# Two-layer graph network on one core: the node stage of the first layer rewritten as an unrolled pipeline over blocks

## The diff under test

It takes the node stage apart and replaces it by straight code without loops.

- ScalarE scales `acc` block by block in place of GpSimd, and VectorE adds `acc2` there. All seven quotients and Gelus are done first, in place in `acc`.
- TensorE turns each block once and multiplies it by the weights of all three types in one product of 384 columns (float32). The bias comes from a product of three rows in bf16 parts, the gains from one of nine rows in bf16 parts. The masks of GpSimd and their 21 turns a round are gone.
- VectorE picks the type of each node: three operations a block, each adding one third of the product times a masked gate. The same slot works on the second half of the round before, block by block.
- The last scaling of the second norm is done by ScalarE.
- `X` is turned within the rounds (two rounds later), and ScalarE copies it.
- GpSimd makes the one-hots of the types and the kept part of the old features.
- The bf16 parts of the gains and biases and the masked gates are made by VectorE behind its clearing of `acc`, ahead of the edge loop.

```diff
+    def upto(self, last):
+        self.eng.wait_ge(self.sem, self.base + self.n - last)
...
-            f3, k3, h3 = by_block(fin, SUMW), by_block(kept), by_block(hbuf)
-            with pool.Fori(0, NR) as i:
...
-            link.leave(NR)
+            X3 = by_block(X)
+            def keep_part(i):
+                bs = slice(i * EC, (i + 1) * EC)
+                if i >= 2:
+                    pool.wait_ge(sem("kept_used"), i - 1)
+                g_.tensor_tensor(by_block(kept[i % 2]), X3[:, bs], spread(ungate[:, bs], P), ALU.mult).then_inc(sem("kept_made"), 1)
+            pool.wait_ge(sem("types_loaded"), 16)
+            then(g_.memset(types2_i[:, N:NPAD], 0))
+            g_.tensor_scalar(onehot9, types2_i, tcol, None, ALU.is_equal).then_inc(sem("types_hot"), 1)
+            for i in range(NR):
+                keep_part(i)
...
+            acc3 = by_block(acc, SUMW)
             def gelu(i):
                 act.wait_ge(sem("aggr_made"), i + 1)
-                act.activation(hbuf, aggr, ACT.Gelu).then_inc(sem("gelu_done"), 1)
...
+                h = acc3[:, i * EC:(i + 1) * EC, 0:P]
+                act.activation(h, h, ACT.Gelu).then_inc(sem("gelu_done"), 1)
+            def scale_kept(i):
+                for b in range(i * EC, (i + 1) * EC):
+                    last = copy(acc3[:, b], acc3[:, b], scale=keep[:, b:b + 1])
+                last.then_inc(sem("acc_scaled"), 1)
+            def root(i):
+                m = mv[i % 2][:, 0 if i < NR else 2 * EC:4 * EC if i else 2 * EC][:, 1::2]
+                act.wait_ge(sem("var_made"), i + 1)
+                act.activation(m, m, ACT.Sqrt).then_inc(sem("root_made"), 1)
+            def copy_hT(i):
+                for n in range(2):
+                    lo, hi = n * 512, min(n * 512 + 512, EW)
+                    act.wait_ge(sem("h_turned"), 2 * i + n + 1)
+                    copy(hT[i % 2][:, lo:hi], bank[6 + n][:, 0:hi - lo]).then_inc(sem("hT_copied"), 1)
+            def copy_x1T(i):
+                for n in range(2):
+                    lo, hi = n * 512, min(n * 512 + 512, EW)
+                    act.wait_ge(sem("x1_turned"), 2 * i + n + 1)
+                    copy(aggT[:, i * EW + lo:i * EW + hi], bank[6 + n][:, 0:hi - lo], scale=cols[:, 7:8]).then_inc(sem("agg_begun"), 1)
+            def normalise(i):
+                st = mv[(i + 1) % 2][:, 2 * EC:4 * EC]
+                act.wait_ge(sem("x1_scaled"), i + 1)
+                for b in range(EC):
+                    last = act.activation(X[:, (i * EC + b) * P:(i * EC + b + 1) * P], normed[i % 2][:, b * P:(b + 1) * P],
+                                          ACT.Identity, bias=st[:, 2 * b:2 * b + 1], scale=st[:, 2 * b + 1:2 * b + 2])
+                last.then_inc(sem("x1_made"), 1)
+            act.wait_ge(sem("keep_made"), 1)
+            scale_kept(0)
+            scale_kept(1)
             gelu(0)
-            copy_hmT(0, range(EC))
-            if NR > 1:
...
-                copy(aggT[:, lo:hi], bank[c % 8][:, 0:hi - lo], scale=cols[:, 7:8]).then_inc(sem("agg_begun"), 1)
+            copy_hT(0)
+            for i in range(1, NR):
+                if i + 1 < NR:
+                    scale_kept(i + 1)
+                gelu(i)
+            for i in range(NR + 1):
+                if i + 1 < NR:
+                    copy_hT(i + 1)
+                if i >= 2:
+                    copy_x1T(i - 2)
+                root(i)
+                if i >= 1:
+                    normalise(i - 1)
+            copy_x1T(NR - 1)
...
-            with pe.Fori(0, NR) as i:
-                pe.wait_ge(sem("types_made"), i + 1)
...
-                pe.wait_ge(sem("gains_used"), i + 1)
+            acc3, X3 = by_block(acc, SUMW), by_block(X)
+            def turn_blocks(of, turned_):
                 for j in range(EC):
-                    last = mm(bank[2 + j // 2][:, j % 2 * 256:j % 2 * 256 + 256], types_n[:, j * P:(j + 1) * P],
-                              bias3[:, 4 * P:6 * P], start=True, stop=True)
+                    last = turn(bank[6 + j // FOUR][:, j % FOUR * P:(j % FOUR + 1) * P], of[:, j], ident)
+                    if j % FOUR == FOUR - 1 or j == EC - 1:
+                        last.then_inc(turned_, 1)
+            def turn_h(i):
+                pe.wait_ge(sem("gelu_done"), i + 1)
+                if i >= 1:
+                    pe.wait_ge(sem("hT_copied"), 2 * i)
+                if i >= 4:
+                    pe.wait_ge(sem("agg_begun"), 2 * (i - 3))
+                turn_blocks(acc3[:, i * EC:(i + 1) * EC, 0:P], sem("h_turned"))
+            def turn_x1(i):
+                pe.wait_ge(sem("x1_made"), i + 1)
+                pe.wait_ge(sem("hT_copied"), 2 * min(i + 4, NR))
+                if i + 4 > NR:
+                    pe.wait_ge(sem("agg_begun"), 2 * i)
+                turn_blocks(X3[:, i * EC:(i + 1) * EC], sem("x1_turned"))
+            def transform(i, js):
+                for j in js:
+                    n = i * EC + j
+                    pe.wait_ge(sem("hT_copied"), 2 * i + j // FOUR + 1)
+                    if n >= 2:
+                        pe.wait_ge(sem("trans_used"), n - 1)
+                    o = bank[n % 2][:, 0:3 * P]
+                    mm(o, hT[i % 2][:, j * P:(j + 1) * P], Wa_s, start=True, stop=False)
+                    mm(o, ones3, ba3, start=False, stop=True).then_inc(sem("trans_made"), 1)
+            def make_gains(i):
+                if i >= 1:
+                    pe.wait_ge(sem("gains_used"), i)
+                for j in range(EC):
+                    last = mm(bank[2 + j // 2][:, j % 2 * 256:j % 2 * 256 + 256], onehot9[:, (i * EC + j) * P:(i * EC + j + 1) * P],
+                              gains9, start=True, stop=True)
                 last.then_inc(sem("gains_made"), 1)
-            pe.wait_ge(sem("x1_made"), NR)
...
-            pe.wait_ge(sem("agg_begun"), len(CH))
+            turn_h(0)
+            pe.wait_ge(sem("types_hot"), 1)
+            make_gains(0)
+            for i in range(NR):
+                transform(i, range(0, 2))
+                if i + 1 < NR:
+                    turn_h(i + 1)
+                transform(i, range(2, 5))
+                if i >= 2:
+                    turn_x1(i - 2)
+                transform(i, range(5, EC))
+                if 0 < i:
+                    make_gains(i)
+            turn_x1(NR - 2)
+            turn_x1(NR - 1)
...
+            for t in range(TYPES):
+                v.tensor_tensor(gmask[:, t * NB:(t + 1) * NB], tmask[:, t * NB:(t + 1) * NB], gate, ALU.mult)
+            then(v.tensor_copy(l9_h, late9))
+            then(v.tensor_tensor(l9_rest, late9, l9_h, ALU.subtract))
+            then(v.tensor_copy(l9_m, l9_rest))
+            then(v.tensor_tensor(l9_l, l9_rest, l9_m, ALU.subtract))
+            for to, (lo, hi), one in ((gains9, (0, 2 * P), third), (ba3, (2 * P, 5 * P), [ident[0:3, j:j + 1] for j in range(3)])):
+                n = to.shape[0]
+                then(v.tensor_scalar(to, l9_h[0:n, lo:hi], one[0], None, ALU.mult))
+                then(v.scalar_tensor_tensor(to, l9_m[0:n, lo:hi], one[1], to, ALU.mult, ALU.add))
+                then(v.scalar_tensor_tensor(to, l9_l[0:n, lo:hi], one[2], to, ALU.mult, ALU.add))
+            then(v.memset(ones3, 1.0))
...
+            acc3, acc2_3, X3 = by_block(acc, SUMW), by_block(acc2, AW)[:, :, 0:SUMW], by_block(X)
+            rd = stat[:, 8 * EC:8 * EC + EC * HEADS]
+            rd3 = rd.rearrange("p (b h) -> p b h", h=HEADS)
+            res_st, normed_st = stat[:, 0:6 * EC], weight[:, 0:6 * EC]
             def aggregate(i):
-                rd = stat[:, 8 * EC:8 * EC + EC * HEADS]
-                rd3 = rd.rearrange("p (b h) -> p b h", h=HEADS)
-                dve.wait_ge(sem("fin_made"), i + 1)
-                then(v.tensor_scalar(rd3, f3[:, :, P:SUMW], 1e-16, None, ALU.add))
+                a = acc3[:, i * EC:(i + 1) * EC]
+                dve.wait_ge(sem("acc_scaled"), i + 1)
+                then(v.tensor_tensor(a, a, acc2_3[:, i * EC:(i + 1) * EC], ALU.add))
+                then(v.tensor_scalar(rd3, a[:, :, P:SUMW], 1e-16, None, ALU.add))
                 then(v.reciprocal(rd, rd))
-                then(v.tensor_tensor(a3.rearrange("p b (h d) -> p b h d", d=DK),
-                                     f3[:, :, 0:P].rearrange("p b (h d) -> p b h d", d=DK),
...
-                dve.sem_inc(sem("x1_made"), 1)
+                h = a[:, :, 0:P].rearrange("p b (h d) -> p b h d", d=DK)
+                v.tensor_tensor(h, h, rd3.unsqueeze(3).to_broadcast([P, EC, HEADS, DK]), ALU.mult).then_inc(sem("aggr_made"), 1)
+            def select(i, j, t):
+                n, r = i * EC + j, res[i % 2][:, j * P:(j + 1) * P]
+                if t == 0:
+                    dve.wait_ge(sem("trans_made"), n + 1)
+                return v.scalar_tensor_tensor(r, bank[n % 2][:, t * P:(t + 1) * P], gmask[:, t * NB + n:t * NB + n + 1],
```

(188 more changed lines are left out.)

18 lines of the change are left out of this document (4 added, 14 removed).

## What the kernel has to compute

```python
aggr = segment_sum(msg * alpha, dst)                 # over edges
h = gelu(aggr)
trans_all = einsum('no,top->tnp', h, Wa) + ba[:, None, :]   # 3 node types
trans = trans_all[node_type, arange(n)]
a = sigmoid(skip)[node_type][:, None]
res = trans * a + node_inp * (1.0 - a)
normed = (res - mean(res)) * rsqrt(var(res) + 1e-05)
y = normed * ln_g[node_type] + ln_b[node_type]
x1 = layernorm(x + y)                                # input of the second layer
```

## Baseline

| what | value |
| --- | --- |
| time, median of 3 runs (lowest to highest) | 4205.75 us (4199.42 to 4206.56) |
| the profiled execution: its own time, its span | 4193.92 us, 4192.1 us |
| busy share of the span: TensorE (PE), VectorE (DVE), ScalarE (ACT), GpSimd (POOL) | 77%, 73%, 30%, 42% |
| mean granted clock of TensorE | 0.858 |
| node stage, from VectorE's one-hot of the types to its last norm | 2573.2 to 2796.1 us |

### One profiled run, no edit

The page is one execution under the profiler, slowest core; times in us unless marked ns, Lnnn a source line. Parts: engine busy times, 40 slices in busy tenths (PEclk is TensorE's granted clock), DMA queues, the critical chain, the costliest instruction groups (busy, mean ns, idle before and its releaser), DMA issues.

```text
span 4192.1 us, 88403 instructions
## 1 busy us (share of the span) xinstructions
PE 3209.4 (77%) x21793; PEld 2205.5 (53%) x21794; DVE 3059.2 (73%) x10669; ACT 1255.4 (30%) x1913; POOL 1773.6 (42%) x1814
## 2 busy tenths in 40 slices
PE   5987888788788888888888844866666666599993
PEld 4764655556556566556655534754434444355551
DVE  3568887777777777777777775779999999733335
ACT  3640111111111111111111110229888988500005
POOL 3026777777777777777777752310000000000000
PEclk9998898888888888887788866559999999899996
DMA  5343333333333333343333400002222222454431
GB/s 149 122 163 89 112 112 112 111 112 112 112 112 112 113 111 112 112 113 112 111 113 111 126 22 4 0 0 107 115 115 107 115 115 115 176 215 202 189 148 31
DMA packets 169363, 465.48 MB, mean 111 GB/s; under 512 B 57023, under 2 KB 90281, under 8 KB 167032
## 3 DMA queue, kind: packets, MB, share of 16 engines
q0 software_dynamic: 82336, 223.26, 18.8%
q1 hardware_dynamic: 80722, 236.06, 14.7%
q10 hardware_dynamic: 6080, 4.19, 0.5%
HBM read 335.70 MB, written 130.13 MB: 111 GB/s over the span
## 4 chain that ended last, share of the span: by engine, by line
PE 27%; POOL 27%; DVE 23%; issue 14%; DMA 3%; DVEq 2%; ACT 2%; ACTq 1%; SPq 1%; POOLq 0%
POOL arena L619 27%; PE psum L1215 11%; DVE arena L1853 11%; PE psum L1200 3%; DVE work L1849 3%; PE psum L956 2%; PE psum L1072 2%; PE psum L1161 2%; PE psum L1024 1%; DVE work L1544 1%; DVE acc L1569 1%; DVEq L381 1%; PE psum L960 1%; PE psum L1154 1%; PE psum L1163 1%
## 5 line engine op out<-in xcount | busy, mean ns | idle before, releaser
L619 POOL DMA_INDIRECT arena<-kvtab,work x1664 | 1592.6, 957 | 728.4 <-issue 504.4
L693 ACT ACTIVATE work<-psum 128x784 f16<-128x784 f32 (+4 forms) x972 | 702.4, 738 | 509.2 <-PE psum L1013 323.5
L1024 PE MATMUL psum<-Qsplit,work 128*128 x5028 | 682.0, 251 | 139.2 <-DVE work L1584 75.8
L1072 PE MATMUL psum<-work 128*128 128x136 f32 x3360 | 716.3, 347 | 46.2 <-DVE acc L1569 30.1
L1200 PE MATMUL psum<-arena,work 128*128 128x392 f16 x2400 | 514.0, 346 | 276.5 <-DVE arena L1853 188.8
L1024 PEld LDWEIGHTS psum<-Qsplit,work 128*128 128x128 bf16 x5028 | 498.1, 100 | 328.7 <-issue 192.3
L1072 PEld LDWEIGHTS psum<-work 128*128 128x128 f32 x3360 | 551.8, 230 | 154.2 <-DVE acc L1569 119.4
L1853 DVE TENSOR_SCALAR arena<-arena,keyslot 128x392 f16<-128x392 f16 x2400 | 580.0, 314 | 0.0
L1200 PEld LDWEIGHTS psum<-arena,work 128*128 128x128 f16 x2400 | 319.8, 144 | 470.4 <-issue 451.9
L1569 DVE TENSOR_TENSOR acc<-psum,acc 128x136 f32 x1680 | 485.0, 289 | 107.1 <-PE psum L1072 62.7
L1584 DVE TENSOR_TENSOR work<-arena,psum 128x512 f32<-128x512 f32 x416 | 275.7, 680 | 332.6 <-DMA arena<-kvtab,work 303.9
(11 more groups left out here) (329 smaller groups left out, 2694.5 us busy)
## 6 DMA issues: line engine op xcount, KB each, us to landing
adj_d<-work SPq DMA_DIRECT2D x112, 784.0 KB, 3.3
work<-adj_d SPq DMA_DIRECT2D x8, 5488.0 KB, 16.1
arena<-adj_d SPq DMA_DIRECT2D x8, 5488.0 KB, 15.7
arena<-kvtab,work POOLq DMA_INDIRECT x1664
kvtab<-work SPq DMA_DIRECT2D x49, 512.0 KB, 2.6
list_d<-work SPq DMA_DIRECT2D x420, 4.5 KB
work<-reset_d SPq DMA_DIRECT2D x104, 64.0 KB
work<-rec_d SPq DMA_DIRECT2D x105, 56.0 KB
```

The costliest lines, as they stand in the source:

```text
L619: return pool.indirect_dma_start(to, None, table, bass.IndirectOffsetOnAxis(ap=idx, axis=0))
L693: return act.activation(to, of, ACT.Copy, **kw)
L1024: last = mm(bank[Q_BANK[q]][:, j * P:(j + 1) * P], hotT[:, t * P:(t + 1) * P], Qsplit[:, bass.ds(regs[t] * (3 * P) + part * P, P)], start= ...
L1072: mm(bank[5 + t % RING // 2][:, t % 2 * 256:t % 2 * 256 + SUMW], hot_step((u + 1) % 2, t), rows3[:, t, 0:SUMW], start=True, stop=True).the ...
```

## Timing with the edit

Faster: a run takes 0.93% less time than it did.

| | before | after |
| --- | --- | --- |
| median (lowest to highest) | 4206.16 us (4199.42 to 4208.78), 4 runs | 4166.89 us (4159.05 to 4172.10), 4 runs |
| profiled execution: time, span | 4193.92, 4192.1 us | 4172.10, 4170.3 us |
| mean granted clock | 0.858 | 0.867 |
| node stage | 2573.2 to 2796.1 us, 222.9 us | 2608.3 to 2772.9 us, 164.6 us |

The ratio is 0.9907 (95% interval 0.9887 to 0.9928), 39 us less by the medians. The profiled pair shows only 22 us: the profiled execution of before lies 12.2 us under the median of before, and that of after 5.2 us over its own. Of this, 6.7 us were lost before the changed code was reached: the clearing of `acc` begins at 348.0 us against 341.3 us. So stages are compared here by their own length.

What follows compares the result with a forecast made beforehand. Overlapping TensorE and VectorE work plus round-end waits set 20.5 us a round; the stage's 26 + 13 + 123 + 13 makes 175 us, 48 less. With 5 us back, net about 43: 4162 us, range 4137 to 4190.

Steps and rivals of the forecast that it cites:

- The front with quotients and Gelus: Start of the node stage: seven quotients and Gelus done up front at 3 to 3.5 us each, 26 us in all.
- The first slot: Node stage, the slot after the quotients and Gelus up front: predicted to take 13 us.
- The last slot and the tail: End of the node stage: last slot and scaling, predicted to take 13 us together.
- The six full slots: Middle of the node stage: six slots at 20.5 us a round, 123 us in all.
- the charge for TensorE: TensorE's work in each node-stage round: 16.5 us at the half clock, overlapping VectorE's 15 to 16 us.
- product and bias: Each node-stage block on TensorE: product of 384 columns unchanged at 1.28 us, bf16 bias adding about 0.3 us.
- The 4 us of handshake at each round's end: Node-stage round's end: gains wait for VectorE's last reads, the next product for the gains, some 4 us more.
- The preparation ahead of the edge loop: Work on VectorE's path before the edge loop: estimated to give 5 us back.
- The turns behind the stage: Turns after the node stage: hidden by the keys, so removing them returns nothing.
- The way to a slower kernel: Node stage: TensorE and VectorE alternate over two banks, 4.9 us for each of 49 blocks, about 4260 us; slower 0.04.

## Afterwards

### Why the prediction was right in sum, and where its steps were off

The prediction was 4162 us, range 4137 to 4190, 44 us less than the 4205.75 us first measured. The time came out at 4166.89 us, 39 us less. Two misses stand in it, of opposite sign: the stage got 58.3 us shorter and not 48, and the merge ahead of it 17.8 us longer, which the sum did not have. That they nearly cancelled is luck; the pieces below are not.

**The main cause.** The rewritten node stage takes 164.6 us in place of 222.9 us, because TensorE's product of one block now runs while VectorE selects from the block before. Before the change VectorE's blend waited for the last product of a whole round, 52.8 us in the seven rounds. With the new overlap taken away (each product waits for the selection before it) the kernel takes 4230.5 us, 63.6 us more, and the stage is 227.3 us, as long as before the change. Part of this is TensorE's clock: the granted clock of the full rounds was 0.74 in the changed kernel and 0.57 without the overlap. With the overlap away and TensorE's idle time filled with six useless turns behind each product, the clock was 0.88 and the kernel took 4202.6 us, 27.9 us less: so much, at the least, the low clock had cost. How much is the overlap alone can be estimated at nearly the same clock: with the overlap in place and only the ends of the rounds filled (0.87) the kernel took 4152.5 us, 50.1 us less than 4202.6. Of these 50.1 us, the useless turns themselves held the chain of waits for 16.8 us, so the overlap is worth about 33 to 50 us there. The cut of the turns is the lesser part: with all 147 put back the kernel took only 8.9 us more. The rest of the rewriting (Gelus first, selection on VectorE, last scaling on ScalarE, no masks) was not taken apart; without the overlap, at the low clock, it brought nothing in sum, 227.3 us against 222.9.

**The pieces of the stage.** The front with quotients and Gelus was put at 26 us and took 26.6 us, though seven at the 3 to 3.5 us named for it are only 21 to 24.5 us; a quotient with its addition took 3.0 us, and VectorE stood waiting for ScalarE's scaling for 5.1 us. The first slot was put at 13 us and took 13.6 us. The last slot and the tail were put at 13 us and took 10.4 us, with ScalarE's last scaling running on beyond that. The six full slots (seven blocks each) were put at 20.5 us each and took 19.0 us. The step that was off is the charge for TensorE, 16.5 us a round at the half clock throughout; it was busy for 14.0 us a round (VectorE for 15.4 us, forecast 15 to 16). At the half clock product and bias were dearer than forecast, 1.58 and 0.43 us against 1.28 and 0.3 us. The 1.28 us were only the part of a product that stood on the chain of waits before the change; the same six passes take 1.58 us elsewhere on that chain. But only the first three or four blocks of a round are worked at the half clock; then the clock has risen and the product takes 0.88 us from start to end. VectorE then sets the pace at about 1.7 to 2.0 us a block, below the 2.1 us forecast. The 4 us of handshake at each round's end were forecast as a mechanism and are there: TensorE stands idle for 4.2 us. What was not seen is that this idle time also slows the work behind it: with 20 useless turns in it the next products ran at the full clock sooner, a round took 17.2 us in place of 19.0, and the kernel 14.4 us less. The Trainium skill ("TensorE: Matmul & The Clock Gate", "What's actually happening") ties the engine's two levels, 1.2 and 2.4 GHz, to its recent activity; the runs with each product held back agree, 0.57 granted with TensorE idle behind each product and 0.88 with that time filled. Before the change TensorE was busy for 83% of the rounds and was granted only 0.50, and no run shows why.

**What was left out.** The sum had no term for the one-hot of the types, a comparison that the change moves from VectorE to GpSimd beside the merge loop ahead of the stage, and gave no reason for leaving it out. It took 16.16 us, and a VectorE operation that otherwise takes 0.34 us took 16.27 us from the same moment. The merge before the stage grew by 17.8 us. With the one-hot on VectorE instead, where it costs 3.5 us, the kernel took 4154.9 us, 12.0 us less. The Trainium skill ("SBUF — State Buffer", "Terms") says of the port pair that VectorE and GpSimd share that it is held "for the full instruction" and the loser fully blocks; this trace agrees for these two operations from and to SBUF, 16.27 us beside 16.16 us.

**The preparation ahead of the edge loop** was estimated at 5 us lost. It takes 6.2 us. Done three times it made the kernel 10.4 us slower than once, so it lies on the path, as said. **The turns behind the stage** were said to give nothing back, since the keys hid them: from the end of the stage to the first one-hot of the next it is 28.6 us after the change and 28.5 us before.

**The sum from the traces**: -58.3 us of the stage, +17.8 us of the merge, +6.2 us of the preparation, -34.3 us, against 39 us less measured (30 to 48 by the interval). The difference lies within it and is not explained further. In the profiled pair itself the parts close: +6.7 us ahead of the clearing, +10.6 us from there to the merge, +17.8 us in the merge, -58.3 us in the stage and +1.4 us behind it are -21.8 us, the difference of the two spans.

**The way to a slower kernel** was that TensorE and VectorE alternate over the two banks, about 4260 us. It did not happen, since TensorE waits only for the block before the last. The run that forces it took 4230.5 us, slower than before the change, so that danger was real and was over-priced by 30 us: a block took 4.0 us and not 4.9.

Two things were not tried. One is the front alone: the quotients and Gelus ahead of all rounds cost 26.6 us at the start, while in the rounds before the change 8.1 us passed in quotient, Gelu and masks each time. No run says how much of the gain is this move. The other is the clock of the kernel before: its rounds ran at 0.50 against 0.74 now, and no run raised it there, so how much of the 58.3 us is the clock stays open.

### What to carry to other kernels

When a stage passes between two engines that are each three quarters busy, first let each work on a different block: here this was worth some 33 to 50 us by the estimate above, and the cut turns 9 us. "Free" work on an idle engine must be checked against what the busy ones do at that moment; one long GpSimd operation beside VectorE's short ones cost nearly its whole length, as the merge got 14.3 us shorter without it. Look at what TensorE does after each wait: if its work there lies on the path, a wait of 4 us costs more than 4 us, and work that fills it can pay (1.8 us a round here).

### What the runs showed of the hardware

- Of VectorE's operations beside GpSimd's 16.16 us one, the one-hot (float32, SBUF to SBUF, scalars from columns) was held to the end, 16.27 us. Beside the next two GpSimd operations (3.32 us for both) the one-hots took 1.77 and 1.51 us in place of 0.34, while the additions between them, with one operand in PSUM, took 0.29 to 0.32 us as elsewhere.
- GpSimd needed 16.16 us for a comparison of 9 x 6272 integers into bf16, VectorE 3.47 us for the same.
- TensorE's clock fell with an idle time even where the engine is mostly busy: 4.2 us without work in a round of 19.7 us, and the products behind it took 1.65 us in place of 0.88. In the filled round, where the longest idle time was 1.0 us, the first took 0.91 us, yet the second was at 1.44 us again.
- Adding work made kernels faster twice, by 27.9 and by 14.4 us.
